# The trajectory's second layer as seven block products in place of eight, with another first-layer preparation and attention

**Trace summary.** How to read it: one execution, slowest core, us unless ns; L and a number is a source line. 1 busy time by engine, 2 the same in 40 slices (tenths; PEclk the granted TensorE clock), 3 DMA queues, 4 the chain that set the end, 5 groups by cost and what they waited for, 6 DMA issues and landing times. The chain is left out here.

```text
span 1629.3 us, 29769 instructions
## 1 busy us (share of the span) xinstructions
PE 1484.7 (91%) x12324; PEld 728.9 (45%) x12324; DVE 897.8 (55%) x1383; ACT 854.3 (52%) x1277; POOL 311.0 (19%) x134
## 2 busy tenths in 40 slices
PE   7699999989788998999999999999999999958888
PEld 4222222212334765666666665654444444325433
DVE  5788889888743545777777776110112011248443
ACT  5587778777343445777777775232222222250341
POOL 1466666765210001000000000000000000020010
PEclk7899999999999998999999999999999999989999
DMA  2000000000020005334443440000000000000000
GB/s 73 1 2 2 2 2 2 2 2 2 1 85 16 1 1 181 130 143 181 165 159 130 182 181 2 1 0 0 1 0 0 0 0 0 5 27 3 2 1 26
DMA packets 21088, 69.92 MB, mean 43 GB/s; under 512 B 736, under 2 KB 17248, under 8 KB 18528
## 3 DMA queue, kind: packets, MB, share of 16 engines
q1 hardware_dynamic: 20672, 67.04, 11.1%
q10 hardware_dynamic: 288, 1.05, 0.2%
HBM read 33.48 MB, written 34.60 MB: 42 GB/s over the span
## 5 line engine op out<-in xcount | busy, mean ns | idle before, releaser
L257 POOL TENSOR_TENSOR l_work<-l_a_scores,l_work 128x2048 f32<-128x2048 f32 x64 | 234.0, 3657 | 120.4 <-PE banks L717 112.9
L1983 PE MATMUL banks<-s_h,pack_l2f_l3f 128*128 128x512 f32 x512 | 221.0, 592 | 0.0
L2012 ACT ACTIVATE s_h<-banks,pack_l2f_l3f 128x512 f32<-128x512 f32 x128 | 88.0, 687 | 239.2 <-PE banks L1983 175.7
L1579 ACT ACTIVATE r_e<-banks,r_max 128x512 f32<-128x512 f32 x256 | 162.1, 685 | 51.2 <-DVE r_max L1620 51.1
L717 PE MATMUL banks<-l_work,pack_l 32*32 32x512 f32 x4096 | 158.0, 603 | 24.7 <-ACT l_work L628 20.0
L661 DVE TENSOR_TENSOR l_work<-banks,sc_negc 128x1024 f32<-128x1024 f32 x128 | 156.1, 1220 | 40.8 <-PE banks L764 25.0
L628 ACT ACTIVATE l_work<-banks,pack_l 128x1024 f32<-128x1024 f32 x128 | 142.6, 1114 | 64.5 <-PE banks L717 63.4
L1614 DVE TENSOR_REDUCE r_raw<-banks 128x1 f32<-128x640 f32 (+1 forms) x128 | 109.8, 858 | 90.5 <-PE banks L1498 88.8
L1518 PE MATMUL banks<-pack_l2a,r_e 128*128 128x128 f32 x1024 | 147.6, 285 | 9.3 <-ACT r_e L1579 9.2
L1983 PEld LDWEIGHTS banks<-s_h,pack_l2f_l3f 128*128 128x128 f32 x512 | 97.3, 190 | 122.5 <-issue 122.5
L1498 PE MATMUL banks<-r_k,r_q 32*128 32x128 f32 (+3 forms) x832 | 148.8, 466 | 1.1 <-DVE r_v L1442 1.1
(11 more groups left out here) (412 smaller groups left out, 2040.3 us busy)
## 6 DMA issues: line engine op xcount, KB each, us to landing
distances<-r_rd SPq DMA_DIRECT2D x16, 2048.0 KB, 6.3
r_band<-distances SPq DMA_DIRECT2D x16, 1536.0 KB, 7.1
pack_l2f_l3f<-pack_dram_l2f SPq DMA_DIRECT2D x1, 2244.5 KB, 10.5
pack_l2f_l3f<-pack_dram_l3f SPq DMA_DIRECT2D x1, 1248.5 KB, 6.3
pack_l<-pack_dram_l SPq DMA_DIRECT2D x1, 1215.0 KB, 5.3
residual<-x ACTq DMA_DIRECT2D x2, 512.0 KB, 4.7
out<-residual SPq DMA_DIRECT2D x4, 256.0 KB, 2.0
pack_l2a<-pack_dram_l2a SPq DMA_DIRECT2D x1, 715.0 KB, 4.3
```

The costliest lines, as they stand in the source:

```text
L257: return pool.tensor_tensor(image(H1R[:, (c + 1) % 3]), bc(A[:, n, 8 * i:8 * i + 4], 2, 16), bc(b, 3, HW), ALU.add)
L1579: act.activation(E[:, t % 2, a * CH:(a + 1) * CH], PS[:, 2 * (t % 2) + a], ACT.Exp, bias=mx[:, t % 2:t % 2 + 1], scale=-1.0).then_inc(sem( ...
L1983: ins = pe.matmul(bank, W["w2"][:, col:col + P], H1[:, c, m], start=(m == 0), stop=(m == HB - 1))
L2012: act.activation(H[:, c, k], PS[:, g % 8], ACT.Tanh, bias=bias).then_inc(sem("tanh"), 1)
```

**Old kernel.**

| what | us |
|---|---|
| median of 3 runs | 1636.7 (1633.75 to 1641.27) |
| the profiled execution | 1631.34, span 1629.3 |
| preparation of the first layer, up to the end of `constants` | 0 to 76.9 |
| bias network (64 cycles) | to 416.8 |
| attention of the first layer | 417.1 to 470.9 |
| guess of the trajectory | 1020.9 to 1082.9 |
| sweep of the trajectory | 1083.8 to 1420.9 |

**Reference program.**

```python
# L0_conv, per sample and group (8 groups of 16 channels)
q = gconv1x1(xn, qw)                       # 1024 queries
off = tanh(pw @ gelu(dwconv6x6(q, stride=4))) * 4     # 64 keys
kv = grid_sample(xn, grid + off);  k, v = gconv1x1(kv, kw), gconv1x1(kv, vw)
pos = grid_q[:, None] - grid_kv[None]      # 1024 x 64 x 2
bias = sign(pos) * log1p(abs(pos))
bias = relu(bias @ w1 + b1); bias = relu(bias @ w2 + b2); bias = bias @ w3 + b3
attn = softmax(q @ k.T * scale + bias);  x = x + out_w @ (attn @ v) + out_b
x = x + mlp(bn2(x))
...
# L2_ffn: 1023 steps of Runge-Kutta 4, from the first pixel on
f = lambda y: tanh(tanh(y @ W1.T + b1) @ W2.T + b2) @ W3.T + b3   # 128 -> 512 -> 512 -> 128
k1 = f(y); k2 = f(y + dt/2*k1); k3 = f(y + dt/2*k2); k4 = f(y + dt*k3)
y = y + dt * (k1 + 2*k2 + 2*k3 + k4) / 6
```

**Modification.**

**Trajectory.** The 512 x 512 matrix of layer 2 and the 512 x 1024 activations (both chunks) are cut in 2 x 2 blocks. Seven products of blocks, with sums of blocks before and after, replace eight. Four combinations of the weights (`SW`) are made once, by VectorE, during the guess. Four combinations of the activations (`TS`) are made in each step (`differences`), and five sums per output half (`early_sums`, `late_sums`). The steps go stage by stage with the samples alternating, eight steps unrolled in a sweep, and a step's layer 3 runs behind the next step's layer 1. The scan and the tests of sample 0 stand in the last step, those of sample 1 behind it. The sum `X2` of sample 0 stands behind the last test.

```diff
+            def second(it, n):
+                pe.wait_ge(sem("h1"), it * 8 + 5)
+                product(0, "a11", 0, H1[:, 0, 0:2]).then_inc(sem("p1"), 1)
+                if n:
+                    pe.wait_ge(sem("taken"), it * 2)
+                product(4, "a11", 1, H1[:, 0, 0:2]).then_inc(sem("p1"), 1)
+                for j in range(2):
+                    x, y, v, z = range(4 * j, 4 * j + 4)
+                    if j == 0:
+                        pe.wait_ge(sem("t"), it * 4 + 2)
+                    product(y, "s2", j, TS[:, 1]).then_inc(sem("p6"), 1)
+                    if j == 0:
+                        pe.wait_ge(sem("t"), it * 4 + 4)
+                    product(v, "s3", j, TS[:, 2]).then_inc(sem("p7"), 1)
+                    product(z, "s1", j, TS[:, 0]).then_inc(sem("p5"), 1)
+                    pe.wait_ge(sem("u2"), it * 2 + j + 1)
+                    product(x, "a12", j, H1[:, 0, 2:4], start=False).then_inc(sem("p2"), 1)
+                    pe.wait_ge(sem("u3"), it * 2 + j + 1)
+                    product(v, "a22", j, TS[:, 3], start=False).then_inc(sem("p4"), 1)
+                    pe.wait_ge(sem("c22"), it * 2 + j + 1)
+                    product(z, "s4", j, H1[:, 1, 2:4], start=False).then_inc(sem("p3"), 1)
+
+            def third(it, n):
+                pe.wait_ge(sem("u2"), it * 2 + 2)
+                pe.wait_ge(sem("h2"), it * 8 + 4)
+                for c in range(2):
+                    for i, m in enumerate(LAST[c]):
+                        if i >= 2:
+                            pe.wait_ge(sem("h2"), it * 8 + (6 + c if i == 2 else 7 + c))
+                        ins = pe.matmul(PS[:, THIRD[c]], W["w3"][:, m * P:(m + 1) * P], H2[:, c, m], start=(i == 0),
+                                        stop=(i == HB - 1))
+                    ins.then_inc(sem("third"), 1)
...
+                for n in range(STEPS):
+                    it = sweep * STEPS + n
+                    first(it, sweep, n)
+                    if n:
+                        third(it - 1, n - 1)
+                    second(it, n)
+                third(it, n)
...
+            def differences(it):
+                b11, b21, b12, b22 = H1[:, 0, 0:2], H1[:, 0, 2:4], H1[:, 1, 0:2], H1[:, 1, 2:4]
+                dve.wait_ge(sem("h1"), it * 8 + 6)
+                dve.tensor_tensor(TS[:, 0], b12, b11, ALU.subtract).then_inc(sem("t"), 1)
+                dve.wait_ge(sem("h1"), it * 8 + 8)
+                dve.wait_ge(sem("t"), it * 4 + 1)
+                dve.tensor_tensor(TS[:, 1], b22, TS[:, 0], ALU.subtract).then_inc(sem("t"), 1)
+                dve.tensor_tensor(TS[:, 2], b22, b12, ALU.subtract).then_inc(sem("t"), 1)
+                dve.wait_ge(sem("t"), it * 4 + 2)
+                dve.tensor_tensor(TS[:, 3], b21, TS[:, 1], ALU.subtract).then_inc(sem("t"), 1)
...
+            def early_sums(it, j):
+                y, v, z = range(4 * j + 1, 4 * j + 4)
+                dve.wait_ge(sem("u1"), it * 2 + j + 1)
+                dve.wait_ge(sem("p6"), it * 2 + j + 1)
+                dve.tensor_tensor(U2[:, j], PS[:, y], U1[:, j], ALU.add).then_inc(sem("u2"), 1)
+                dve.wait_ge(sem("p7"), it * 2 + j + 1)
+                dve.wait_ge(sem("u2"), it * 2 + j + 1)
+                dve.tensor_tensor(U3[:, j], PS[:, v], U2[:, j], ALU.add).then_inc(sem("u3"), 1)
+                dve.wait_ge(sem("p5"), it * 2 + j + 1)
+                dve.wait_ge(sem("u3"), it * 2 + j + 1)
+                dve.tensor_tensor(C22[:, j], PS[:, z], U3[:, j], ALU.add).then_inc(sem("c22"), 1)
+
+            def late_sums(it, j):
+                v, z = 4 * j + 2, 4 * j + 3
+                dve.wait_ge(sem("p4"), it * 2 + j + 1)
+                dve.tensor_tensor(C21[:, j], PS[:, v], U2[:, j], ALU.add).then_inc(sem("c21"), 1)
+                dve.wait_ge(sem("p3"), it * 2 + j + 1)
+                dve.tensor_tensor(C12[:, j], PS[:, z], U2[:, j], ALU.add).then_inc(sem("c12"), 1)
```

```diff
-PE_TAPS = 12
-ON_POOL = (0, 2, 4)
-ON_DVE = (1, 3, 5, 7, 6)
+PE_TAPS = 16
-UNIT_ORDER = ("u0", "u1", "s1", "u2", "s0", "u3", "s3", "u4", "s2", "u5", "s5", "u6", "s4", "u7", "s7", "s6")
-SAMPLE_ORDER = tuple(int(x[1]) for x in UNIT_ORDER if x[0] == "s")
+UNIT_ORDER = ("u0", "u1", "s0", "u2", "s1", "u3", "s2", "u4", "s3", "u5", "s4", "u6", "s5", "u7", "s6", "s7")
...
-                pool.wait_ge(sem("b"), 2)
-                rows_sum(pool, A, B, H1R, 0).then_inc(sem("added"), 1)
+        for c in range(8):
+            pool.wait_ge(sem("hat"), c + 1)
+            if c >= 2:
+                pool.wait_ge(sem("sampled"), c - 1)
+            pool.tensor_tensor(wt[:, c % 2], hx[:], hy[:, c % 2], ALU.mult).then_inc(sem("wt"), 1)
 
...
+        def b_out(g):
+            n, i = g // 2, g % 2 * 2
+            dve.tensor_copy(B[:, :, n::PAIRS, i:i + 2].rearrange("p r b i x -> p b r (i x)"),
+                            PS[:, 2:2 + NB].rearrange("p b (r y) -> p b r y", r=2)).then_inc(sem("b"), 1)
+
+        for g in range(8):
+            a_out(g)
+            b_out(g)
+        dve.wait_ge(sem("a"), 2)
+        dve.wait_ge(sem("b"), 2)
+        rows_sum(dve, A, B, H1R, 0).then_inc(sem("added_first"), 1)
         dve.wait_ge(sem("sampled"), 8)
```

```diff
+            def values(k):
+                pe.wait_ge(sem("pt"), PAIRS * (k + 1))
+                if k == 0:
+                    pe.wait_ge(sem("vt_out"), 2)
+                if k >= 2:
+                    pe.wait_ge(sem("att"), k - 1)
+                for q in range(PAIRS):
+                    pe.matmul(PS[32 * q:32 * q + 32, VALUES + k % 2], VT[:, k // 2 * PAIRS + q, 32 * q:32 * q + 32],
+                              PT[:, k % 2, q], start=True, stop=True, tile_position=(0, 32 * q))
+                if k >= 2:
+                    pe.wait_ge(sem("added"), k - 1)
+                for q in range(PAIRS):
+                    ins = pe.matmul(PS[32 * q:32 * q + 32, TOTALS + k % 2], W["total"], PT[:, k % 2, q], start=True,
+                                    stop=True, tile_position=(0, 32 * q))
+                ins.then_inc(sem("valued"), 1)
+
+            def project(k):
+                pe.wait_ge(sem("att"), k + 1)
+                pe.matmul(PS[:, TOTALS + k % 2], W["out_w"], ATT[:, cols(k)], start=True, stop=True
+                          ).then_inc(sem("proj"), 1)
 
...
+            def divide(k):
+                dve.wait_ge(sem("inverse"), k + 1)
+                dve.tensor_tensor(ATT[:, cols(k)], PS[:, VALUES + k % 2], R[:, k % 2], ALU.mult).then_inc(sem("att"), 1)
+
+            def add(k):
+                dve.wait_ge(sem("proj"), k + 1)
+                x = X[:, cols(k)]
+                dve.scalar_tensor_tensor(x, PS[:, TOTALS + k % 2], W["out_b"], x, ALU.add, ALU.add).then_inc(sem("added"), 1)
+
...
+                    act.activation(PT[:, n // PAIRS % 2, n % PAIRS], PS[:, BACK + n % 2], ACT.Copy).then_inc(sem("pt"), 1)
+                if s >= 5 and s % PAIRS == 1:
+                    k = s // PAIRS - 1
+                    act.wait_ge(sem("valued"), k + 1)
+                    if k >= 2:
+                        act.wait_ge(sem("att"), k - 1)
+                    act.activation(R[:, k % 2], PS[:, TOTALS + k % 2], ACT.Ln).then_inc(sem("log"), 1)
+                    act.wait_ge(sem("log"), k + 1)
+                    act.activation(R[:, k % 2], R[:, k % 2], ACT.Exp, scale=-1.0).then_inc(sem("inverse"), 1)
```

More of the change, by code:

```diff
@@ L484, in _ @@
+        negated(0)
+        act.wait_ge(sem("added_first"), 1)
+        for part in range(2):
+            h = H1R[:, 1, 2 * part:2 * part + 2]
+            act.activation(h, h, ACT.Relu).then_inc(sem("relu"), 1)
+        negated(1)
     @block.tensor
@@ L506, in _ @@
             pe.matmul(PS[:, CONV, 0:NB * KEYS], TAP[:, t], tap(t), start=(t == 0), stop=False)
+        pe.wait_ge(sem("xt_act"), 2)
+        for _ in range(2):
+            keep_clock(W["ident"], busy)
         pe.wait_ge(sem("conv_dve"), 1)
@@ L842, in _ @@
                     back(s - 1)
[L843 to L848 removed]
+                if s >= 5 and s % PAIRS == 1:
+                    values(s // PAIRS - 1)
+                if s >= 7 and s % PAIRS == 3:
+                    project(s // PAIRS - 1)
         @block.vector
@@ new lines, in product @@
+            def product(bank, name, j, b, start=True, stop=True):
+                for m in range(2):
+                    ins = pe.matmul(PS[:, bank], combined(SW, w2, name, j, m), b[:, m], start=start and m == 0,
+                                    stop=stop and m == 1, skip_group_check=True)
+                return ins
+            def second(it, n):
[19 more added lines that the diff above has]
+                    product(z, "s4", j, H1[:, 1, 2:4], start=False).then_inc(sem("p3"), 1)
@@ new lines, in gap_whole, with sizes @@
+            def gap_whole(sweep, b):
+                at = b * PIX + CH - 1
+                dve.wait_ge(sem("moved"), sweep * 4 + 2 * b + 2)
+                dve.wait_ge(sem("part"), sweep * NB + b + 1)
```

(16 more changed lines are left out.)

520 lines of the change are left out of this document (241 added, 279 removed).

**Estimate beforehand.** TensorE was taken to bound the kernel, busy 1484.7 of 1629.3 us, with VectorE and a GpSimd chain bounding the attention. Savings of 22.7 + 13.1 + 4.8 = 40.6 us gave 1590.7, against the median 1596.1; forecast 1595, range 1584 to 1608.

**Effect.** Change in run time: -2.8%.

The changed kernel took 1592.9 us (median of 4 runs, 1583.8 to 1595.5), the kernel before 1636.3 us on the same chip: ratio 0.9721, 95% interval 0.9674 to 0.9769. The forecast was 1595.

The account below looks back on a forecast made before the run.

Parts of the forecast that it names:

- 32 products: Trajectory: 44 products in place of 48 per evaluation; eight evaluations save 32 x 0.858 = 27.5 us.
- the turn: Trajectory: TensorE's wait where the loop over the samples turns goes away, 1.0 us saved.
- the stalls: Trajectory: bank 4 waits for the previous step's chunk 1 slope and sum; 2 x 0.4 + 4 x 0.6 = 3.2 us lost.
- the end: Trajectory: difference, partial gap and sum X2 stand before the flag after the last product; 2.6 us more.
- The cover of the sums: Trajectory: layer 2's sums hide behind 3.4 us of products, 2.5 to spare; rival of partly bare sums 1610, chance 0.05.
- the transposes of the values: Attention: eight transposes standing before the second tile cost up to 1.06 us.
- my end of 7.6: Preparation: upper end of the forecast saving, 7.6 us with all cycles at full clock.
- three cycles and the constants at half: Preparation: three group cycles of 4.70 us, four of 3.75, constants 3.64; constants end at 72.1, 4.8 us saved.
- The rival of no gain: Preparation: all seven cycles stay at half clock, 4.70 us each; constants end at 76.9, total 1600; chance 0.12.
- the path from the last fetch to the constants: Preparation: VectorE's sum, small operations, maximum and masked products, 8.8 us; constants start at 59.1 + 9.4.
- The line "no gain" for the two extra products: Preparation: extra and tap products end when VectorE's 20 taps do, near where the last product stood: no gain.
- No other rival: Besides no gain: sums partly bare 0.05 or all bare 0.01, sweep clock falling 0.01, second sweep (1909) 0.02.

Follow-up runs that it names:

- The second profile: The changed kernel, unaltered, run again on the chip of the kernel with three follow-up edits together: 1597.5 us (6 runs), constants end at 71.5, profiled execution 1586.3.
- the second comparison: The changed kernel, unaltered, against the kernel before on one chip: 1597.5 us (6 runs) against 1635.6, ratio 0.977.
- the run without the waits: The third layer's two banks exchanged against the changed kernel: 1589.9 us, first to last product 302.24 us, no gaps, steps of 37.76 us.

**Why the prediction was right.**

**Trajectory: 22.7 forecast, 22.65 measured** (337.14 - 314.49, by both profiles). The terms were off in both directions: 32 products gave 27.5, as forecast; the turn 1.28 in place of 1.0; the stalls cost 3.93 in place of 3.2; the end 2.19 in place of 2.6. The stalls' step had the right place, the right number (six, two of them shorter) and the right owner. Its durations were neither right as rows (0.25 and 0.45, I said 0.4 and 0.6) nor as cost (0.52 and 0.72): I took a gap's length for its price. The cover of the sums and the weights' combinations (72.1 us from the last wait of the second layer's attention to the sweep, before 72.6) held.

**Attention: 13.1 forecast, 14.1 to 14.9 measured.** Four tiles take 8.13 us, forecast 8.2, with 1.10 bare, forecast 1.0. Too much was put down for the transposes of the values: up to 1.06, really nothing, since TensorE does them while VectorE works on the first tile. The stretch to the last addition was 39.65 us, forecast 40.5. The 0.8 us between 14.1 and 14.9 are the last projection (L823), which took 1.98 us in the first profile and 1.12 in the second, at the lower and the higher clock.

**Preparation: 4.8 forecast.** The first profile after saved 8.9 us, more than my end of 7.6 with all cycles at full clock: the constants ran at full clock too (1.93 us), and I had left them at 3.64 in every case. The clock was the open part, and I took three cycles and the constants at half. The second profile of the same kernel is like that, by two rows of its TensorE timeline:

```profile
54.19 1.14 PE L533 MATMUL banks<-l_f,pack_l 32*128 32x512 f32 x8 [1.42 <-DVE l_work L381]
...
68.14 3.39 PE L669 MATMUL banks<-sc_negc,pack_l 128*32 128x256 f32 x32
```

The eighth group starts at 54.19 (forecast 55.4) and the constants end at 71.5 (forecast 72.1). Over the seven profiles with this preparation they end between 67.8 and 71.5, median 70.9: 6.0 us saved. Cycles of 3.76 us at full clock (3.75 forecast) and VectorE's sum with GpSimd in its way, 3.32 (2.3 + 0.9), came as forecast. The rival of no gain (all cycles at half clock) is seen in none.

One step was wrong, the path from the last fetch to the constants. I let the constants wait for VectorE's maximum and masked products, added up 8.8 us and then set 9.4, 0.6 of it from no row. It was 10.3 us (55.83 to 66.10 in the first profile), and the wait that ends last is another. Rows of VectorE and of ScalarE, first profile:

```profile
63.03 1.28 DVE L404 TENSOR_TENSOR l_vm<-banks,pack_l 128x512 f32<-128x512 f32 x2
```

```profile
63.05 1.97 ACT L451 ACTIVATE sc_negc<-banks,sc_negb 128x2048 f32<-128x2048 f32 x1 [1.84 <-PE banks L274]
```

VectorE's masked products end at 64.31, ScalarE's second row offsets (`negc`) at 65.02, and only then TensorE goes on (L688, then the constants). In all ten profiles with the new preparation this wait is ended by ScalarE. So the path goes from `kv` over TensorE's row offsets (L274) to ScalarE. VectorE's maximum and masked products, 4.9 us of my sum, are not on it; its first sum is, since `kv` stands behind it. That the total came near is in part luck. In the second profile the groups begin 0.7 us earlier than I said, their cycles take 0.5 less and the constants 0.25 less, and this path is 0.85 longer (13.95 us from the eighth group's start to the constants', forecast 13.1). The line "no gain" for the two extra products hid their 0.9 us, while four taps fewer on VectorE end its part about 1.3 us earlier (17.9 to 18.5, with the old preparation 19.3 to 19.8).

**The rest.** Of the 47.3 us of the two profiles, 3.4 lie in the experts, which ran at clock 1.00 in place of 0.94. That is no effect of the change: the second profile of the changed kernel took 77.5 us there again. With the usual clock the parts sum to 6.0 + 14.9 + 22.65 = 43.6 us. That the medians gave 43.4 is luck: the second comparison gave 38.1. The forecast 40.6 lies between the two. No other rival came: clock 1.00 in the sweep, in spite of six waits, and one sweep.

**What to carry to other kernels.**

Price a removed product from the row where nothing else bounds, and look for the first product of a step that needs what the step before leaves last: one bank number cost 3.9 us here. Put a VectorE operation on two SBUF inputs and a GpSimd one one after the other on purpose, or the one on the critical path waits for the other's end. Look up which signal ends the last wait before the instruction that you want earlier: here it was ScalarE's, and the 4.9 us of VectorE that I counted stood beside the path. Compare stages, not medians, where a change is worth less than the spread of one kernel's executions, and take a second profile before you explain an unchanged stage.

**What the runs showed of the hardware that I had not expected.**

- A wait of TensorE cost more here than its row says: 0.45 us of idle time, 0.72 of step; 0.25 and 0.52. The matmuls' ends are modelled, and the run without the waits shows the difference.
- The same instructions with the same waits run at either level of the clock, 1.2 or 2.4 GHz, from one execution to the next. The windows of the guess ahead of the trajectory, 999 to 1023 us, first in the changed kernel, then in that with the sums made twice, whose instructions are the same up to there and start within 1.3 us of the same time (columns as in the earlier trace rows, with all engines):

```profile
999.00:1023.00 24.00, 21.75 (x162) 14.20 (x161) 5.61 (x18) 6.63 (x21) 0.00 (x0) 1.00 0.00 1
```

```profile
999.00:1023.00 24.00, 23.52 (x96) 14.12 (x96) 3.06 (x11) 4.91 (x13) 0.00 (x0) 0.53 0.01 1
```

  The second had done 96 matmuls in place of 162 by then. Six runs of the changed kernel had spans of 1584.5 to 1601.5 us at mean clocks of 0.976 to 0.964, nearly in order: 1.4 us for each 0.001. What decides the level in such a stretch is open; no run here varied it.
- From the fourth unit group at the latest, the clock is kept through waits of 1.42 us in every cycle of the new preparation. Behind them the constants took anything from 1.93 to 3.64 us. In the old one, all three profiles have one wait of 4.25 us there, and the group behind it takes 2.09 us. That the wait is the cause wasn't tried by itself.
